# A branch for rare rows moved behind the first of two replacements, and a drain taken out of the way back

## The diff under test

For tiles of step 1 the single branch at L1478 becomes two. The first tests only whether the search has to be repeated (`IS_BAD`, which no tile here needs). Then the marks and the first replacement are issued, the latter without a wait for its end, and behind it stands the test for more than 16. At `keep` a drain now waits for what is under way, and the second replacement follows. In the code that is branched to, the marks of the third replacement still have a drain behind them, and the replacement itself has none before the branch back. For tiles of step 0 the order of the instructions stays.

```diff
--- before.py
+++ after.py
@@ -1467,7 +1467,7 @@
                 row = trp[0][0:1, 0:P] if s and a else ms[0:1, D:D + P]
                 V.tensor_reduce(worst[0:1, k:k + 1], row, AX_X, ALU.max).then_inc(flag_read, 1)
 
-            before_mend, flag_of, replacements = {}, {}, {}
+            before_mend, before_more, flag_of, replacements = {}, {}, {}, {}
 
             def open_mask(s, a):
                 k, ga = a % NK, NT * s + a
@@ -1475,12 +1475,19 @@
                 dve.wait_ge(flag_read, ga + 1)
                 flagged = V.value_load(worst[0:1, k:k + 1], min_val=0, max_val=2 * BAD)
                 before_mend[s, a], flag_of[s, a] = nc.cur_bb, flagged
+                if not always:
+                    dve.br_cmp(flagged, 1, on_true=f"mend_{s}_{a}", on_false=f"keep_{s}_{a}", comp_op="IS_GE")
+                    nc.switch_bb(f"keep_{s}_{a}")
+                    return
+                dve.br_cmp(flagged, IS_BAD, on_true=f"retry_{s}_{a}", on_false=f"sure_{s}_{a}", comp_op="IS_GE")
+                nc.switch_bb(f"sure_{s}_{a}")
+                before_more[s, a] = nc.cur_bb
+                replacements[s, a] = cut_ties(s, k, 0, always)
+                seq.step(next(replacements[s, a]))
+                seq.mark(next(replacements[s, a]))
                 dve.br_cmp(flagged, 8 * always + 1, on_true=f"mend_{s}_{a}", on_false=f"keep_{s}_{a}", comp_op="IS_GE")
                 nc.switch_bb(f"keep_{s}_{a}")
-                if always:
-                    replacements[s, a] = cut_ties(s, k, 0, always)
-                    seq.step(next(replacements[s, a]))
-                    seq.step(next(replacements[s, a]))
+                V.drain()
 
             def cut_more(s, a):
                 for ins in replacements.get((s, a), ()):
@@ -1500,18 +1507,24 @@
             def mend(s, a):
 
                 k, always = a % NK, ALWAYS_CUT[s]
-                nc.switch_bb(f"mend_{s}_{a}", parent=before_mend[s, a])
+                nc.switch_bb(f"mend_{s}_{a}", parent=before_more[s, a] if always else before_mend[s, a])
                 mended, flagged = nc.cur_bb, flag_of[s, a]
-                dve.br_cmp(flagged, IS_BAD, on_true=f"retry_{s}_{a}", on_false=f"cut_{s}_{a}_{always}", comp_op="IS_GE")
+                if not always:
+                    dve.br_cmp(flagged, IS_BAD, on_true=f"retry_{s}_{a}", on_false=f"cut_{s}_{a}_0", comp_op="IS_GE")
+                    nc.switch_bb(f"cut_{s}_{a}_0")
                 for i in range(always, max(ROUNDS)):
-                    nc.switch_bb(f"cut_{s}_{a}_{i}")
-                    for ins in cut_ties(s, k, i, i + 1):
-                        drained(ins)
+                    if i > always:
+                        nc.switch_bb(f"cut_{s}_{a}_{i}")
+                    parts = cut_ties(s, k, i, i + 1)
+                    drained(next(parts))
+                    next(parts)
+                    if not always:
+                        V.drain()
                     if i + 1 < max(ROUNDS):
                         dve.br_cmp(flagged, 8 * i + 9, on_true=f"cut_{s}_{a}_{i + 1}", on_false=f"keep_{s}_{a}", comp_op="IS_GE")
                     else:
                         dve.br(f"keep_{s}_{a}")
-                nc.switch_bb(f"retry_{s}_{a}", parent=mended)
+                nc.switch_bb(f"retry_{s}_{a}", parent=before_mend[s, a] if always else mended)
                 if s == 0:
                     drained(V.memset(lo[:, k, :], 0.0))
                     drained(V.tensor_copy(hi[:, k, :], full[:, k, :]))
@@ -1527,9 +1540,12 @@
                         bisect(k)
                         mask_by_index(k)
                         drained(V.memset(cut[:, k:k + 1], 0.0))
-                for ins in cut_ties(s, k, always, max(ROUNDS)):
-                    drained(ins)
-                dve.br(f"keep_{s}_{a}")
+                if always:
+                    dve.br(f"sure_{s}_{a}")
+                else:
+                    for ins in cut_ties(s, k, 0, max(ROUNDS)):
+                        drained(ins)
+                    dve.br(f"keep_{s}_{a}")
 
             def read_acc(s, u):
                 if s:
```

## The computation

```python
def _adj_from_feats(Xa, W1, W2, W3):                 # N = 2048 rows, P_NUC = 0.9
    Q = Xa @ W1
    K = Xa @ W3
    logits = Q @ W2 @ K.T / TAU
    idx = jnp.argsort(-logits, axis=1)
    vals = jnp.take_along_axis(logits, idx, axis=1)
    csum = jnp.cumsum(jax.nn.softmax(vals, axis=1), axis=1)
    k_i = jnp.sum(csum < P_NUC, axis=1) + 1          # how many a row keeps
    ...
    masked = jnp.where(keep, logits, -jnp.inf)
    return jax.nn.softmax(masked, axis=1)

for s in range(2):                                   # STEPS
    A = _adj_from_feats(Xa, W1, W2, W3)
    Xf = Rf @ Xf
    Xb = Rb @ Xb
    Xa = A @ Xa
    Z = Z + (Xf @ U1[s] + Xb @ U2[s] + Xa @ U3[s])
# then Y = X + Z, layer norm of Y, and x + that
```

## Where the time went without the edit

| | |
|---|---|
| median of 3 runs | 933.75 us (933.62 to 935.45) |
| profiled execution, its time | 932.75 us |
| its span in the trace | 931.0 us |
| TensorE matmul busy | 824.2 us (89%) |
| VectorE busy | 734.8 us (79%) |
| ScalarE busy | 559.2 us (60%) |
| GpSimd busy | 555.8 us (60%) |
| L1462 on 128x2048, VectorE | 36 times, 82.0 us, 2277 ns each |
| L1458, VectorE | 20 times |

### One profiled run, no edit

One profiled execution on the slowest core, in us unless ns is written; L12 is line 12 of the kernel. 1 busy time (PEld: TensorE's weight loads), 2 busy tenths in 40 slices (PEclk: granted clock), 3 DMA queues, 4 the chain that ended last, 5 costly groups with the idle time before them and its releaser, 6 DMA issues. The chain is left out here.

```text
span 931.0 us, 14258 instructions
## 1 busy us (share of the span) xinstructions
PE 824.2 (89%) x4326; PEld 691.5 (74%) x4326; DVE 734.8 (79%) x1972; ACT 559.2 (60%) x775; POOL 555.8 (60%) x1421
## 2 busy tenths in 40 slices
PE   5897999999999989989988898979869988879996
PEld 5775887778887777869878777768657776667775
DVE  6758899899999898625468888889699888878962
ACT  5474666656666655336866766777747776863122
POOL 4044455565455553126897888878858888886120
PEclk9887999999999999989999999989979999999998
DMA  5077667776777664000000422221202223420311
GB/s 190 2 245 219 202 219 201 221 232 181 202 227 205 215 192 114 1 1 1 1 1 1 182 91 92 91 92 52 106 27 91 90 91 100 184 91 18 130 74 52
DMA packets 25335, 110.01 MB, mean 118 GB/s; under 512 B 2976, under 2 KB 10912, under 8 KB 19104
## 3 DMA queue, kind: packets, MB, share of 16 engines
q1 hardware_dynamic: 22944, 92.23, 27.2%
q0 software_dynamic: 2304, 16.78, 9.3%
HBM read 73.35 MB, written 35.65 MB: 117 GB/s over the span
## 5 line engine op out<-in xcount | busy, mean ns | idle before, releaser
L1033 ACT COPY pt<-trp 128x512 f32<-128x512 f32 x128 | 72.0, 588 | 147.9 <-PE trp L797 144.0
L811 PE MATMUL ms<-xa,pt 128*128 128x256 f32 x512 | 128.7, 402 | 20.4 <-ACT pt L1033 20.0
L1013 ACT ACTIVATE junk<-e,tr 128x2048 fp8e4<-128x2048 f32 x64 | 128.1, 2002 | 24.6 <-POOL tr L311 16.2
L1021 ACT ACTIVATE junk<-e,tr 128x2048 fp8e4<-128x2048 f32 x64 | 128.3, 2004 | 3.7
L811 PEld LDWEIGHTS ms<-xa,pt 128*128 128x128 f32 x512 | 99.7, 203 | 37.2 <-issue 24.2
L811 PE MATMUL ms<-hy,pt 128*128 128x256 f32 x512 | 115.9, 379 | 0.8 <-ACT pt L1033 0.8
L1339 DVE MAX8 cand<-win 128x8 f32<-128x128 f32 x512 | 105.3, 280 | 2.2
L811 PEld LDWEIGHTS ms<-hy,pt 128*128 128x128 f32 x512 | 94.8, 190 | 13.4 <-issue 1.2
L763 PE MATMUL acc<-h_split,st_hi 128*128 128x512 f32 x256 | 96.6, 415 | 0.0
L797 PE MATMUL trp<-ident,e 128*128 128x128 f32 x512 | 73.0, 283 | 26.4 <-DVE p_inv L1493 26.3
L1336 DVE SCALAR_TENSOR_TENSOR win<-e,tr 128x1024 f32<-128x1024 f32 x64 | 82.7, 1292 | 15.2 <-POOL tr L311 13.7
(11 more groups left out here) (227 smaller groups left out, 2088.1 us busy)
## 6 DMA issues: line engine op xcount, KB each, us to landing
s_rows<-in_adj_dram SPq DMA_DIRECT2D x16, 1024.0 KB, 8.4
st_store<-st_hi SPq DMA_DIRECT2D x32, 512.0 KB, 3.1
st_store<-st_lo SPq DMA_DIRECT2D x32, 512.0 KB, 4.0
colacc<-in_adj_dram POOLq DMA_DIRECT2D x16, 1024.0 KB, 11.1
st_even<-st_store SPq DMA_DIRECT2D x8, 2048.0 KB, 7.8
st_odd<-st_store SPq DMA_DIRECT2D x8, 2048.0 KB, 8.0
x_in<-in_x_dram SPq DMA_DIRECT2D x4, 512.0 KB, 5.5
x_again<-in_x_dram SPq DMA_DIRECT2D x1, 2048.0 KB, 12.1
```

The costliest lines, as they stand in the source:

```text
L811: last = nc.tensor.matmul(ms[:, 0:D], pt[:, j % 2, b, :], rhs[:, i, :], start=(i == 0), stop=(i == NT - 1))
L1013: nc.scalar.activation(junk[:, :], e[:, k, :], ACT.Relu, bias=tr[:, k, 0:1], scale=-1.0, accum_out=gs[:, k, 0:1], saturate=False).then_inc ...
L1021: nc.scalar.activation(junk[:, :], e[:, k, :], ACT.Sign, bias=tr[:, k, 0:1], scale=-1.0, accum_out=gs[:, k, 1:2], saturate=False).then_inc ...
L1033: nc.scalar.copy(pt[:, j % 2, :, :], trp[j % 2][:, :]).then_inc(pt_copied, 1)
```

## On the chip

The changed kernel took 919.97 us (median of 4 runs, 918.34 to 922.2) against 933.68 us before (931.16 to 935.45). The profiled execution took 918.34 us with a span of 916.5 us.

The account below looks back on a forecast made before the run. VectorE and the chain feeding its search bound step 1's loop together; 9.7 us saved on VectorE, less 0.8 us for drains and some 2 us swallowed elsewhere, leaves about 7 us: 927.0 us, range 923.0 to 931.0 us.

Parts of the forecast that it names:

- the way out is hidden behind the 2.28 us replacement: In step 1's four branching tiles, the jump runs during the first replacement; nearly all hidden, perhaps 0.5 us stays.
- the 5.15 us on the way back of the second tile: Second branching tile's return jump, apparently from instructions being brought in; 2.28 us of the 5.15 us can hide.
- The term for that tile: Second branching tile: about 1.5 + 2.3 us of VectorE's waits saved.
- the sum: VectorE's savings in four tiles: 1.5 us each for first and third, about 1.5 + 2.3 second, 2.9 fourth; together 9.7 us.
- shifted code might bring late instructions elsewhere: Strongest way to no gain: in other tiles, a stall or two like the 5.15 us, uncovered by a replacement; 935 us.
- other engines swallow about 2 us and the drains 0.8 us: Step 1: search can't start before GpSimd's threshold, swallowing some 2 us; 16 drains at 0.05 us more each cost 0.8 us.
- the way back's 0.4 us would be hidden too: First branching tile's return jump left 0.39 us, to be hidden behind the third replacement.

## Afterwards

### Why the direction was right and the size was not

The forecast was 927.0 us with a range of 923.0 to 931.0 us; the kernel took 919.97 us, 13.7 us less than the 933.68 us before.

- **The main cause: jumps of VectorE into far code, which had stood largely uncovered, are now covered or cheaper.** In four of the 16 tiles of step 1 some row needs a third replacement, and VectorE jumps to far code for it (the way out) and returns (the way back). VectorE's waits at these jumps fell from 16.5 to 2.3 us, and the loop of step 1 became 11.0 us shorter. The cause has two parts. The first is the overlap intended by the change: with the first replacement waited for before the branch, and all else as changed, the waits on the way out were 2.90 to 3.19 us each instead of 0.50 to 0.63, and the kernel took 931.26 us. The second is an accident of addresses: in the old kernel the far code of the second of these tiles ran over the end of a block of 128 instructions (the bad crossing), and with 64 idle instructions in a part that never runs, and nothing else changed, the old kernel took 926.18 us instead of about 934. The two are not simply added. With the bad crossing in the code of one tile the medians are 932.22 to 934.29 us for the old order and 923.18 us for the new one (84 idle instructions put it back there), so the new order is worth 9 us or more; without the crossing they are 926.18 and 919.97 us, 6.2 us. The crossing is worth about 8 us in the old order by the medians (4.5 us in the loop) and 3.2 us in the new (2.1 us in the loop, and at the edge of the noise). The change got both at once.
- **That the way out is hidden behind the 2.28 us replacement, leaving about 0.5 us: right.** 0.50, 0.59, 0.63 and 0.59 us are left. Of the waits in the first tile 1.5 us went, as forecast; in the third 1.1 us against 1.5; in the fourth 2.7 us (3.63 + 0.41 - 0.59, less 0.77 us that it now waits for its flags first) against 2.9.
- **That the 5.15 us on the way back of the second tile would keep 2.9 us, as only the replacement's 2.28 us hide it: this step failed.** The term for that tile was 3.8 us, and 8.1 us of waits went (1.61 + 1.97 + 5.15 - 0.59), of which 7.4 us reached the loop. A wait of 1.97 us inside the tile's extra code, ahead of the third replacement, was not in the sum at all. The 5.15 us was rightly taken for instructions being brought in, but taken as something that the way back brings with it. It was not: the three other ways back waited 0.4 us. This tile's extra code ran over the end of a block of 128 instructions, which cost 1.97 us at the crossing, and the way back then had to fetch again: a packet of instructions started 1.9 us ahead of its first instruction. Beside the load of a strip of 2 MB that took 5.15 us, and 2.86 us with that load held back. Why the fetch was needed again is inferred: the block of the regular code was no longer held. The change moved the code, and the crossing fell elsewhere. Putting it back by 84 idle instructions brought the two waits back (2.13 and 1.31 us) and made the changed kernel take 923.18 us; moving it in the old kernel to the first of the four tiles, by 112 idle instructions, moved the waits there (2.01 and 5.98 us) and left the time at 932.78 us. Even with the crossing put back the way back left 1.31 us and not 2.9, as its fetch started ahead of the strip's load there. This term accounts for 3.6 of the 6.7 us by which the gain (13.7 us) exceeded the forecast one (about 7); most of the rest, 3.5 us in the profiles, arose ahead of the loop and has no term in the sum (see what stays open).
- **That shifted code might bring late instructions elsewhere, for 935 us: the mechanism is real, the draw came out the other way.** The same mechanism was taken as a risk only, though the old kernel had drawn the bad case in one tile, so that a shift could also gain.
- **That other engines swallow about 2 us and the drains 0.8 us: about right.** 13.4 us less of waits (16.5 - 2.3, less the 0.77 us for flags) gave 11.0 us in the loop, so 2.4 us were swallowed in all, against 2.8 forecast. The third of the four tiles shows it: 1.1 us fewer waits, and from the search before its mask to the second one behind it took 51.7 us both before and after. A drain in place of a wait costs 0.06 us.
- **That the way back's 0.4 us would be hidden too, behind the third replacement: right, and small.** With the drain ahead of it put back alone it waited 0.43 to 0.45 us in each of the four tiles, and the kernel took 922.24 us, 2.3 us more, with intervals that overlap.

The Trainium skill, in "Runtime: NRT & Kernel Launch", section "Instruction fetch mechanics", says that a taken branch whose target is not in the small window of instructions held makes the engine wait for a DMA fetch. The crossings that were placed by counting in the compiled program lay both at an odd and at an even multiple of 128 instructions, if its first instruction stands 64 into a block (85 times 128 in the old kernel, 80 times in the one with 112 idle instructions). They lie 640 instructions apart, which is no multiple of 256, so the block that these runs show is 128 instructions.

What stays open: by single traces the crossing costs 4.5 us in the old kernel's loop, by the medians 8.1 us. The profiled executions also differ ahead of the loop, by 3.5 us between before and after, in code that does the same work in the same order. There the granted clock of TensorE between 30 and 60 us of the span was 0.72 of full speed in the profile before and 0.89 after, means over parts at 2.4 and at 1.2 GHz (the figure ahead of the last two in each line: us, busy and instructions of the engines, clock, DMA share, GB/s). Before, and then after:

```profile
30.00:60.00 30.00, 25.92 (x125) 22.92 (x125) 14.96 (x29) 14.02 (x18) 3.58 (x8) 0.72 0.28 94
```

```profile
30.00:60.00 30.00, 24.81 (x149) 21.20 (x148) 18.64 (x35) 16.48 (x23) 5.72 (x16) 0.89 0.38 119
```

In that stretch the old order had 0.72 in three profiles (as it was, with the load held back, with 112 idle instructions), and 0.94 with 64 idle instructions; the new order had 0.89 in three, and 0.77 with the drain put back. The first search of the loop came at 547.5 to 548.8 us in those three with 0.72 and at 544.6 to 546.0 us in the other five. One execution of each can't say whether that is chance or goes with the kernel. Over all executions the time follows the mean granted clock: the 45 of the old kernel beside the experiments reach from 925.46 us at 0.966 to 938.66 us at 0.953, some 7 us for each 0.01, with a median of 0.957, and the four of the changed kernel had 0.962 to 0.968. Shorter waits may themselves raise that mean, so how much of the 13.7 us is the clock's doing is not settled. The loop's stretch leaves out what arose ahead of it, but not differences of the clock within it (0.95 of full speed before, 0.96 after).

### What to carry to other kernels

Put a data-dependent branch behind an instruction of the engine that runs about as long as the jump takes and is not waited for: here a taken jump into far code took 2.9 to 3.2 us uncovered and 0.5 to 0.7 us behind a replacement of 2.28 us, at 0.06 us for the drain that the tiles without the jump pay. Where a profile has waits that end by "issue" beside a branch, look at the DMA queue for instructions in that stretch, and before crediting an edit with their disappearance, run the old kernel with a few idle instructions in a part that never runs: that alone gave 8.1 us here, where the whole edit gave 13.7. An edit that only moves code can gain or lose as much, so such a gain can be had by placing the code, and lost again by the next edit.

### What the runs showed of the hardware beyond that

- A jump of VectorE to code not at hand: the first instruction there ran 1.8 to 2.0 us after the start of its packet, and a second packet followed the first by 2.4 us (611.97 and 614.34 us before). The way back was cheap (0.4 us) where the far code stayed in one block of 128 instructions, and took 2.86, 5.15 and 5.98 us uncovered where it had run into the next. That the block of the way back is then pushed out is inferred from this, not seen.
- A fetch of instructions is held up by data on the DMA queues: the same way back took 5.15 us beside a 2 MB load and 2.86 us without it, and its packet started 3.3 us and 1.1 us behind the instruction that the jump followed. Yet with these 2.3 us gone the kernel still took 933.61 us.
